# Attention output as one product of 257 columns: the context's low and high halves side by side, a PSUM bank for each head, sums copied out whole

## The chip, the cores and the metric

The kernel runs on the 8 cores of one Trainium2 chip. Each core has 128 of the 1024 tokens and its own copy of weights and context; the cores don't talk to each other. The metric is device time in microseconds of the slowest core. Before the change three runs gave 386.22, 386.3 and 386.5 us, median 386.3.

## The reference, cut to what matters

Two layers over x (1024 tokens x 128): an attention-like part and a mixture of experts in each. The change touches the second layer's cross attention:

```
x = x + L1_xattn(layernorm(x), ctx, ctx)          # ctx: 6404 keys x 128
Q = xn Wq^T + bq ; K = ctx Wk^T + bk ; V = ctx Wv^T + bv     # 16 heads of 64
attn = softmax(Q K^T / 8) ; out = (attn V, heads joined) Wo^T
```

The kernel folds the weight matrices into the queries and the outputs, so that it works on the context itself: for each head, scores are (folded query) . ctx, and what is summed over the keys is exp(score) x [ctx, 1]. The column of ones gives the sum for the softmax, so each head has 128 + 1 = 129 columns of output (AUG). The division by that sum and the folded value and output matrices come after.

## The kernel before, in words

6404 keys are padded to 51 tiles of 128 (KT). 16 heads go in 8 groups of two (GROUPS, PAIR). A step is 4 key tiles, so a group has 13 steps (STEPS), the last of them with 3 tiles; there are 104 steps (TOTAL). A step's scores, 4 tiles x 256 (two heads x 128 tokens), fill one of two PSUM tensors of two banks each (score_ps).

fp32 operands are split in two 16-bit halves, and each product is made from three: high x high, high x low, low x high. For scores these are L634, L635 and L638 (256 columns each, three for each tile). For the output (weigh, L659 to L661) the stationary operand is the weights' half, 128 keys x 128 tokens, and the moving one the context's: ctx_h with the column of ones (129 columns), ctx_l (128), ctx_h again (129), for each tile and head. They sum into pv(g), one bank for a group of two heads; groups take the two banks in turn, so group g+1 sums into one while g's is still being read.

The order of work is written out: each engine runs a loop over turns t, and each kind of work is done for the step t minus its lag. In turn t:

- TensorE: scores(t), then now and then transposes and small products of an ended group (turn_maxima, turn_output, output), then weigh of the step t - 19 (group 0), t - 20 (group 1) or t - 21 (later groups) (WEIGH_LAGS). Scores of a step wait until the maximum of the step before the last has been taken (max_done).
- ScalarE: evacuate_whole(t) (L749) copies scores to a slot of a ring in SBUF; raise_step (L759) is the exp of step t - 16, in place; scale_output (L774) scales an ended group's sums by 1/sum from PSUM.
- VectorE: maximum_whole(t) (L902), which waits for the evacuation (both read the bank); subtract_shift (L944) of step t - 15; invert (L956), the reciprocal of the sums, at the start of a turn; add_output. last_maximum folds a group's maxima at its end.
- GpSimd: rest (L857), the low half of a step's weights, after its exp; every fourth turn from 39 to 71 also the low half of an expert's weights (L1012).

At the group ends one step of lag is added twice, so turns 32 and 46 weigh nothing. In the last group four steps have their low half made on VectorE with a second exp on ScalarE (LATE_RESTS: steps 93, 96, 99, 102). After turn 103 there are no scores; TensorE only weighs. Then comes the expert block (from L1020 on), whose one_hot_first_max has small VectorE operations on 8 columns (L168, L169, L171) while GpSimd splits weights (L1012). keep_warm (L122) issues products that nobody reads.

Of the kernel before, what the change touches and what calls it, by code (L numbers as in the profile page):

```python
# [12 lines left out]
P = 128  # L13
# [20 lines left out]
STEP_W = 2 * BANK  # L34
SLOTS = 23
SHIFT_LAG, EXP_LAG = STEPS + 2, STEPS + 3
# [16 lines left out]
AUG = D + 1  # L53
AUG_W = D + 2
PIECES = 8
# [127 lines left out]
class Operands:  # L183
# [3 lines left out]
    def __init__(self, nc, ctx):  # L187
# [13 lines left out]

        self.ctx_h, self.ctx_l = sb("ctx_h", [P, KT, AUG_W], FP16), sb("ctx_l", [P, KT, D], FP16)
        self.ctx_raw = sb("ctx_raw", [P, KT, D])
# [315 lines left out]
def attention_block(nc, x, ident, ident16, ones, ones16, ops, aw, first, experts):  # L519
# [3 lines left out]
    with ExitStack() as ctx:  # L523
# [6 lines left out]
        row_shift = sb("row_shift", [P, PAIR])  # L530
        diagonal = sb("diagonal", [P, ROWS], BF16)
        inverse, scaled, weighted = sb("inverse_sums", [P, PAIR]), sb("scaled", [P, ROWS]), sb("weighted", [P, ROWS])

# [3 lines left out]
        bank = lambda u: score_ps[u % BANKS // 2][:, u % 2 * BANK:(u % 2 + 1) * BANK]  # L537
        pv = lambda g: pv_ps[:, g % 2 * BANK:(g % 2 + 1) * BANK]
        side = lambda g: side_ps[:, g % 2 * BANK:(g % 2 + 1) * BANK]
# [17 lines left out]
        shift_done, exp_done, rest_done, late_rest, pv_done = (  # L557
            sem(n) for n in ("shift_done", "exp_done", "rest_done", "late_rest", "pv_done"))
        inverted, scaled_ready, out_turned, weighted_ready, out_full, out_added = (
            sem(n) for n in ("inverted", "scaled_ready", "out_turned", "weighted_ready", "out_full", "out_added"))  # L560
# [29 lines left out]
        def _(pe):  # L590
# [50 lines left out]
            def weigh(t, i):  # L641
                g, s = place(t)
                if i == 0:
                    pe.wait_ge(exp_done, t + 1)
                    if t == 0:
                        pe.wait_ge(ones_set, 2)
                        pe.wait_ge(ctx_low, PIECES)
                    if t in LATE_RESTS:
                        pe.wait_ge(late_rest, LATE_RESTS.index(t) + 1)
                    else:  # L650
                        pe.wait_ge(rest_done, t + 1 - len([late for late in LATE_RESTS if late < t]))
                for k in range(2 * i, 2 * i + unit_tiles(2 * s + i)):
                    tile = 4 * s + k
                    for j in range(PAIR):
                        p = slice(k * ROWS + j * TOK, k * ROWS + (j + 1) * TOK)
                        out = pv(g)[:, j * ROWS:j * ROWS + AUG]
                        begin = tile == 0 and j == 0
                        end = tile == KT - 1
                        nc.tensor.matmul(out, high(t)[:, p], ops.ctx_h[:, tile, 0:AUG], start=begin, stop=False, skip_group_check=True)  # L659
                        nc.tensor.matmul(out[:, 0:D], high(t)[:, p], ops.ctx_l[:, tile, :], start=False, stop=False, skip_group_check=True)  # L660
                        last = nc.tensor.matmul(out, low(t)[:, p], ops.ctx_h[:, tile, 0:AUG], start=False, stop=end, skip_group_check=True)  # L661
                if i == units_of(s) - 1:
                    last.then_inc(pv_done, 1)
# [43 lines left out]
            for t in range(TURNS):  # L707
                ended, since = place(t)
                turns = 1 <= ended <= GROUPS and since == TURN_AT
                spreads = 1 <= ended <= GROUPS and since == (LAST_SPREAD_AT if ended == GROUPS else SPREAD_AT)  # L710
                if t < TOTAL:
                    for i in range(units_of(place(t)[1])):
                        scores(t, i)
                        if t in QUERY_AT:
                            (query, key_query)[i](t)
                    if turns:
                        turn_maxima(ended - 1)
# [4 lines left out]
                for w in weighed_at(t):  # L722
                    for i in range(units_of(place(w)[1])):
                        weigh(w, i)
# [5 lines left out]
            output(GROUPS - 1)  # L730
            keep_warm(nc, pv_ps, ones16, 18)

        @block.scalar
        def _(act):
# [26 lines left out]
            def make_diagonal(g):  # L761
# [5 lines left out]
                last.then_inc(diagonal_ready, 1)  # L767

            def scale_output(g):
                act.wait_ge(inverted, g + 1)  # L770
                if g:
                    act.wait_ge(out_turned, g)
                for j in range(PAIR):
                    last = nc.scalar.activation(scaled[:, j * D:(j + 1) * D], pv(g)[:, j * ROWS:j * ROWS + D], ACT.Copy, scale=inverse[:, j:j + 1])  # L774
                last.then_inc(scaled_ready, 1)
# [27 lines left out]
            nc.scalar.activation(ops.table_warmer[:], ones[:, 0:1], ACT.Exp)  # L803
            for t in range(TURNS):
                if t < WHOLE_FROM:
                    evacuate(t, 0)
# [65 lines left out]
        def _(dve):  # L872
# [78 lines left out]
            def invert(g):  # L951
                dve.wait_ge(pv_done, (g + 1) * STEPS)
                if g:
                    dve.wait_ge(scaled_ready, g)
                sums = pv(g).rearrange("p (two r) -> p two r", two=2)[:, :, D]
                nc.vector.reciprocal(inverse[:], sums).then_inc(inverted, 1)  # L956

# [245 lines left out]
```

## Time and profile before

| | |
|---|---|
| median of three runs | 386.3 us |
| the profiled execution's own time | 386.57 us |
| its span, slowest core (7) | 384.8 us |
| spans of the eight cores | 379.2 to 384.8 us |
| busy: TensorE / its weight loads / VectorE / ScalarE / GpSimd | 350.3 / 325.6 / 301.6 / 261.5 / 240.8 us |

The span runs from the first to the last instruction of a core. Busy time is the time in which at least one instruction of an engine was running; the records of pipelined products overlap, so the space between starts, not the duration, tells what one product costs.

### The profile page before, as it was taken

The numbers are of one execution on the slowest core, as the hardware profiler recorded it, in microseconds if no ns is written. First come the engines' busy times: TensorE is split into PE (matmuls) and PEld (weight loads), VectorE is DVE, ScalarE is ACT, GpSimd is POOL, SyncE is SP. The second block draws the span as 40 slices with busy tenths as digits, with TensorE's granted clock in tenths as the row PEclk, the third lists the DMA queues.
The fourth block names the chain that finished last, engine by engine and source line by source line (L and its number), as shares of the span: only waits on it lengthen the run. The fifth ranks groups of instructions, "written<-read, shape, count | busy, mean of one in ns | idle before, by whom it ended". The sixth has DMA issues, their size and how long they took to land. (4 is left out here: it accounts for less than half of the span.)

```text
span 384.8 us, 10384 instructions; the slowest of 8 cores (379.2 to 384.8 us)
## 1 busy us (share of the span) xinstructions
PE 350.3 (91%) x4439; PEld 325.6 (85%) x4439; DVE 301.6 (78%) x412; ACT 261.5 (68%) x352; POOL 240.8 (63%) x156
## 2 busy tenths in 40 slices
PE   1289499987999999999999999999999999798997
PEld 1279487766999989989999999999999999698987
DVE  3762227889999989898989989898999989981553
ACT  3655267767878878786778778777868785982311
POOL 2650589005766767787788787766757677975500
PEclk9999889999999999999999999999999999989999
DMA  7999800600000000000000000000000006600000
GB/s 172 293 324 294 285 13 2 247 0 2 3 2 2 2 3 2 2 2 2 3 2 2 2 2 3 2 2 3 2 2 2 2 2 226 269 2 2 3 2 9
DMA packets 5727, 21.02 MB, mean 55 GB/s; under 512 B 1305, under 2 KB 1714, under 8 KB 5298
## 3 DMA queue, kind: packets, MB, share of 16 engines
q1 hardware_dynamic: 5682, 20.36, 16.3%
q8 instruction: 35, 0.57, 0.6%
q14 instruction: 10, 0.08, 0.1%
HBM read 20.30 MB, written 0.07 MB: 53 GB/s over the span
## 5 line engine op out<-in xcount | busy, mean ns | idle before, releaser
L857 POOL TENSOR_TENSOR score_ring<-score_ring 128x1024 f16<-128x1024 f32 (+1 forms) x100 | 186.0, 1864 | 86.9 <-ACT score_ring L759 86.6
L659 PE MATMUL pv<-ctx_h,score_ring 128*128 128x129 f16 x816 | 144.1, 221 | 0.4 <-POOL score_ring L857 0.3
L661 PE MATMUL pv<-ctx_h,score_ring 128*128 128x129 f16 x816 | 144.1, 220 | 0.0
L660 PE MATMUL pv<-ctx_l,score_ring 128*128 128x128 f16 x816 | 144.0, 219 | 0.0
L944 DVE TENSOR_TENSOR score_ring<-score_ring,side 128x1024 f32<-128x1024 f32 (+1 forms) x104 | 123.0, 1190 | 0.5 <-PE side L675 0.5
L749 ACT ACTIVATE score_ring<-scores 128x1024 f32<-128x1024 f32 (+1 forms) x91 | 91.7, 1007 | 42.4 <-issue 27.3
L759 ACT ACTIVATE score_ring<-score_ring 128x1024 f32<-128x1024 f32 (+1 forms) x104 | 107.2, 1036 | 15.8 <-DVE score_ring L944 14.8
L634 PE MATMUL scores<-region 128*128 128x256 f16 x408 | 111.3, 273 | 3.7 <-DVE running_max L902 2.5
L638 PE MATMUL scores<-region 128*128 128x256 f16 x408 | 111.2, 273 | 0.0
L635 PE MATMUL scores<-region 128*128 128x256 f16 x408 | 111.2, 273 | 0.0
L902 DVE TENSOR_TENSOR running_max<-scores,running_max 128x1024 f32<-128x1024 f32 x77 | 94.1, 1222 | 19.0 <-ACT score_ring L749 16.8
L660 PEld LDWEIGHTS pv<-ctx_l,score_ring 128*128 128x128 bf16 x816 | 80.4, 99 | 0.9
L659 PEld LDWEIGHTS pv<-ctx_h,score_ring 128*128 128x128 bf16 x816 | 80.0, 98 | 1.5 <-ACT score_ring L759 0.5
L661 PEld LDWEIGHTS pv<-ctx_h,score_ring 128*128 128x128 f16 x816 | 79.8, 98 | 0.0
L634 PEld LDWEIGHTS scores<-region 128*128 128x128 f16 x408 | 40.5, 99 | 9.3 <-DVE running_max L902 4.2
L638 PEld LDWEIGHTS scores<-region 128*128 128x128 f16 x408 | 39.9, 98 | 4.6
L635 PEld LDWEIGHTS scores<-region 128*128 128x128 f16 x408 | 39.9, 98 | 3.6
L343 POOL TENSOR_TENSOR region<-score_ring,region 128x896 f16<-128x896 f32 (+2 forms) x8 | 13.6, 1731 | 13.5 <-DVE region L153 7.7
L891 DVE TENSOR_TENSOR running_max<-scores,running_max 128x512 f32<-128x512 f32 x22 | 15.0, 691 | 4.1 <-ACT score_ring L741 4.1
L741 ACT ACTIVATE score_ring<-scores 128x512 f32<-128x512 f32 (+1 forms) x26 | 15.2, 589 | 3.0 <-PE scores L638 2.3
L1102 ACT ACTIVATE score_ring<-up_ps 128x512 f32<-128x512 f32 x9 | 5.4, 597 | 14.9 <-PE up_ps L1074 14.9
L1012 POOL TENSOR_TENSOR region<-region 128x512 f16<-128x512 f32 x9 | 9.1, 1043 | 8.5 <-DVE xT L153 8.5
(183 smaller groups left out, 366.7 us busy)
## 6 DMA issues: line engine op xcount, KB each, us to landing
ctx_raw<-in_up SPq DMA_DIRECT2D x1, 2304.0 KB, 8.8
region<-in_gate SPq DMA_DIRECT2D x1, 2304.0 KB, 10.9
region<-in_down SPq DMA_DIRECT2D x1, 2304.0 KB, 15.2
score_ring<-in_ctxT SPq DMA_DIRECT2D x5, 448.0 KB, 7.0
score_ring<-in_up SPq DMA_DIRECT2D x4, 512.0 KB, 13.4
score_ring<-in_down SPq DMA_DIRECT2D x4, 512.0 KB, 14.5
ctx_raw<-in_ctx_tiles SPq DMA_DIRECT2D x5, 384.0 KB, 15.0
ctx_raw<-in_ctx_tiles SPq DMA_DIRECT2D x3, 448.0 KB, 15.5
```

The lines of the kernel that those rows point to most:

```text
L634: nc.tensor.matmul(out, ops.ctxT_h[:, keys], ops.q_h[:, q], start=True, stop=False)
L635: nc.tensor.matmul(out, ops.ctxT_l[:, keys], ops.q_h[:, q], start=False, stop=False)
L638: last = nc.tensor.matmul(out, ops.ctxT_h[:, keys], ops.q_l[:, q], start=False, stop=True)
L659: nc.tensor.matmul(out, high(t)[:, p], ops.ctx_h[:, tile, 0:AUG], start=begin, stop=False, skip_group_check=True)
L660: nc.tensor.matmul(out[:, 0:D], high(t)[:, p], ops.ctx_l[:, tile, :], start=False, stop=False, skip_group_check=True)
L661: last = nc.tensor.matmul(out, low(t)[:, p], ops.ctx_h[:, tile, 0:AUG], start=False, stop=end, skip_group_check=True)
L741: nc.scalar.activation(slot(t)[:, i * BANK:i * BANK + w], bank(u)[:, 0:w], ACT.Copy).then_inc(evacuated, 1)
L749: nc.scalar.activation(slot(t)[:, 0:w], score_ps[t % 2][:, 0:w], ACT.Copy).then_inc(evacuated, units_of(s))
L759: nc.scalar.activation(slot(t)[:, 0:w], slot(t)[:, 0:w], ACT.Exp, scale=EXP_SCALE).then_inc(exp_done, 1)
L857: nc.gpsimd.tensor_tensor(low(t)[:, 0:w], slot(t)[:, 0:w], high(t)[:, 0:w], ALU.subtract).then_inc(rest_done, 1)
L902: nc.vector.tensor_tensor(running, scores, running, ALU.max).then_inc(max_done, units_of(s))
L944: nc.vector.tensor_tensor(by_tile, by_tile, spread(g).unsqueeze(1).to_broadcast([P, n, ROWS]), ALU.subtract).then_inc(shift_done, 1)
```

## The change

The context's halves come to lie side by side in one tensor, ctx_both: 128 columns of the low half, 128 of the high half and the ones. One product of 257 columns replaces high x high and high x low. Its output is 257 columns wide: the sum over the low half, the sum over the high half, and the softmax sum; the third product (low x high) adds to the last 129 of them. So each head needs a bank, and both banks of pv are in use for each group. The two parts are added after the sums are copied out: ScalarE copies both banks' 257 columns to SBUF (raw, take_raw), VectorE makes the reciprocal and the addition from there (invert), ScalarE scales the result in SBUF. TensorE's first weighing of a group waits for that copy (raw_taken). The weighing of a group's last step is moved ahead of the scores of its turn, as long as there are scores in that turn. The last group keeps its three products and is read from PSUM. The ring has 22 slots instead of 23.

```diff
-SLOTS = 23
+SLOTS = 22
+CTX_W = 2 * D + 2
+STACKED = 2 * D + 1
...
-        self.ctx_h, self.ctx_l = sb("ctx_h", [P, KT, AUG_W], FP16), sb("ctx_l", [P, KT, D], FP16)
+        self.ctx_both = sb("ctx_both", [P, KT, CTX_W], FP16)
+        self.ctx_l, self.ctx_h = self.ctx_both[:, :, 0:D], self.ctx_both[:, :, D:CTX_W]
...
+        raw = sb("raw_out", [P, PAIR, STACKED])
...
-        pv = lambda g: pv_ps[:, g % 2 * BANK:(g % 2 + 1) * BANK]
+        pv = lambda j: pv_ps[:, j * BANK:j * BANK + STACKED]
...
+                if s == 0 and i == 0 and g:
+                    pe.wait_ge(raw_taken, g)
...
-                        out = pv(g)[:, j * ROWS:j * ROWS + AUG]
-                        begin = tile == 0 and j == 0
-                        end = tile == KT - 1
-                        nc.tensor.matmul(out, high(t)[:, p], ops.ctx_h[:, tile, 0:AUG], start=begin, stop=False, skip_group_check=True)
-                        nc.tensor.matmul(out[:, 0:D], high(t)[:, p], ops.ctx_l[:, tile, :], start=False, stop=False, skip_group_check=True)
-                        last = nc.tensor.matmul(out, low(t)[:, p], ops.ctx_h[:, tile, 0:AUG], start=False, stop=end, skip_group_check=True)
+                        both, whole = pv(j), pv(j)[:, D:STACKED]
+                        begin, end = tile == 0, tile == KT - 1
+                        if g < GROUPS - 1:
+                            nc.tensor.matmul(both, high(t)[:, p], ops.ctx_both[:, tile, 0:STACKED], start=begin, stop=False, skip_group_check=True)
+                        else:
+                            nc.tensor.matmul(whole, high(t)[:, p], ops.ctx_h[:, tile, 0:AUG], start=begin, stop=False, skip_group_check=True)
+                            nc.tensor.matmul(whole[:, 0:D], high(t)[:, p], ops.ctx_l[:, tile, :], start=False, stop=False, skip_group_check=True)
+                        last = nc.tensor.matmul(whole, low(t)[:, p], ops.ctx_h[:, tile, 0:AUG], start=False, stop=end, skip_group_check=True)
...
+                ahead = [w for w in weighed_at(t) if place(w)[1] == STEPS - 1 and t < TOTAL]
+                for w in ahead:
+                    for i in range(units_of(STEPS - 1)):
+                        weigh(w, i)
                 if t < TOTAL:
                     for i in range(units_of(place(t)[1])):
                         scores(t, i)
...
                 for w in weighed_at(t):
-                    for i in range(units_of(place(w)[1])):
+                    for i in range(units_of(place(w)[1]) if w not in ahead else 0):
                         weigh(w, i)
...
-            keep_warm(nc, pv_ps, ones16, 18)
+            keep_warm(nc, score_ps[0], ones16, 18)
...
+            def take_raw(g):
+                act.wait_ge(pv_done, (g + 1) * STEPS)
+                if g:
+                    act.wait_ge(inverted, g)
+                nc.scalar.activation(raw[:], pv_ps[:].rearrange("p (two w) -> p two w", two=2)[:, :, 0:STACKED], ACT.Copy).then_inc(raw_taken, 1)
...
-                    last = nc.scalar.activation(scaled[:, j * D:(j + 1) * D], pv(g)[:, j * ROWS:j * ROWS + D], ACT.Copy, scale=inverse[:, j:j + 1])
+                    cut = slice(j * D, (j + 1) * D)
+                    src = scaled[:, cut] if g < GROUPS - 1 else pv(j)[:, D:2 * D]
+                    last = nc.scalar.activation(scaled[:, cut], src, ACT.Copy, scale=inverse[:, j:j + 1])
...
             for t in range(TURNS):
+                for w in weighed_at(t):
+                    if place(w)[1] == STEPS - 1 and place(w)[0] < GROUPS - 1:
+                        take_raw(place(w)[0])
                 if t < WHOLE_FROM:
...
             def invert(g):
-                dve.wait_ge(pv_done, (g + 1) * STEPS)
                 if g:
                     dve.wait_ge(scaled_ready, g)
-                sums = pv(g).rearrange("p (two r) -> p two r", two=2)[:, :, D]
-                nc.vector.reciprocal(inverse[:], sums).then_inc(inverted, 1)
+                if g == GROUPS - 1:
+                    dve.wait_ge(pv_done, (g + 1) * STEPS)
+                    sums = pv_ps[:].rearrange("p (two w) -> p two w", two=2)[:, :, 2 * D]
+                    nc.vector.reciprocal(inverse[:], sums).then_inc(inverted, 1)
+                    return
+                dve.wait_ge(raw_taken, g + 1)
+                nc.vector.reciprocal(inverse[:], raw[:, :, 2 * D])
+                if g:
+                    dve.wait_ge(out_turned, g)
+                nc.vector.tensor_tensor(scaled[:].rearrange("p (two d) -> p two d", two=2), raw[:, :, 0:D], raw[:, :, D:2 * D],
+                                        ALU.add).then_inc(inverted, 1)
```

## Rows read from the trace of the kernel before

**Rows 1.** The page's engines: busy us, share, instructions.
```profile
PE 350.3 (91%) x4439; PEld 325.6 (85%) x4439; DVE 301.6 (78%) x412; ACT 261.5 (68%) x352; POOL 240.8 (63%) x156
```

**Rows 2.** Windows: stretch, us, busy us of each engine, granted clock, DMA.
```profile
203.55:238.47 34.92, 34.92 (x472) 33.18 (x470) 31.81 (x37) 26.73 (x31) 27.93 (x18) 1.00 0.01 2
...
129.09:166.33 37.24, 36.68 (x482) 34.26 (x481) 33.98 (x39) 28.83 (x33) 28.06 (x17) 1.00 0.01 2
```

**Rows 3.** The page's costliest groups: busy, mean ns, idle before and releaser.
```profile
L659 PE MATMUL pv<-ctx_h,score_ring 128*128 128x129 f16 x816 | 144.1, 221 | 0.4 <-POOL score_ring L857 0.3
...
L659 PEld LDWEIGHTS pv<-ctx_h,score_ring 128*128 128x128 bf16 x816 | 80.0, 98 | 1.5 <-ACT score_ring L759 0.5
...
L741 ACT ACTIVATE score_ring<-scores 128x512 f32<-128x512 f32 (+1 forms) x26 | 15.2, 589 | 3.0 <-PE scores L638 2.3
```

**Rows 4.** Timeline of TensorE in the drain: start, duration, instruction.
```profile
349.01 0.22 PE L659 MATMUL pv<-ctx_h,score_ring 128*128 128x129 f16 x1
...
352.92 0.22 PE L659 MATMUL pv<-ctx_h,score_ring 128*128 128x129 f16 x1
```

**Rows 5.** Timeline of TensorE at turns 31 to 33, and at turn 59.
```profile
124.15 0.27 PE L634 MATMUL scores<-region 128*128 128x256 f16 x1
...
125.46 0.22 PE L659 MATMUL pv<-ctx_h,score_ring 128*128 128x129 f16 x1
...
126.48 0.27 PE L634 MATMUL scores<-region 128*128 128x256 f16 x1
...
128.11 0.28 PE L634 MATMUL scores<-region 128*128 128x256 f16 x1 [0.15 <-DVE running_max L902]
...
199.92 0.22 PE L659 MATMUL pv<-ctx_h,score_ring 128*128 128x129 f16 x1
```

**Rows 6.** Timeline of VectorE: turn 31, turns 59 and 60, one of 128x256.
```profile
126.83 1.23 DVE L902 TENSOR_TENSOR running_max<-scores,running_max 128x1024 f32<-128x1024 f32 x1 [0.32 <-ACT score_ring L749]
...
201.28 1.22 DVE L902 TENSOR_TENSOR running_max<-scores,running_max 128x1024 f32<-128x1024 f32 x1 [0.32 <-ACT score_ring L749]
202.43 1.21 DVE L944 TENSOR_TENSOR score_ring<-score_ring,side 128x1024 f32<-128x1024 f32 x1
203.55 0.16 DVE L956 RECIPROCAL inverse_sums<-pv 128x2 f32<-128x2 f32 x1
...
250.44 0.41 DVE L917 TENSOR_TENSOR running_max<-side,running_max 128x256 f32<-128x256 f32 x1
```

**Rows 7.** Timeline of ScalarE at turn 59: evacuation and exp.
```profile
200.17 1.03 ACT L749 ACTIVATE score_ring<-scores 128x1024 f32<-128x1024 f32 x1 [0.70 <-issue]
201.09 1.05 ACT L759 ACTIVATE score_ring<-score_ring 128x1024 f32<-128x1024 f32 x1
```

**Rows 8.** Timeline of GpSimd: turn 59, and the expert block.
```profile
202.21 1.90 POOL L857 TENSOR_TENSOR score_ring<-score_ring 128x1024 f16<-128x1024 f32 x1 [0.77 <-ACT score_ring L759]
...
360.60 5.04 POOL L1012 TENSOR_TENSOR region<-region 128x512 f16<-128x512 f32 x5 [8.49 <-DVE xT L153]
```

**Rows 9.** Timeline of VectorE in the expert block, two inputs in SBUF.
```profile
362.92 0.74 DVE L168 TENSOR_TENSOR gates<-logits,peak 128x8 f32<-128x8 f32 x1
363.70 0.96 DVE L169 TENSOR_TENSOR value<-gates,rank 128x8 f32<-128x8 f32 x1
...
364.89 0.77 DVE L171 TENSOR_TENSOR gates<-value,peak 128x8 f32<-128x8 f32 x1
```

**Rows 10.** Timeline of TensorE in the drain, turns 112 and 114.
```profile
330.96 0.22 PE L659 MATMUL pv<-ctx_h,score_ring 128*128 128x129 f16 x1
...
336.59 0.44 PE L680 MATMUL side<-ident,scaled 128*128 128x128 f32 x2 [2.26 <-ACT scaled L774]
```

**Rows 11.** Timeline of ScalarE in the drain.
```profile
330.35 2.94 ACT L759 ACTIVATE score_ring<-score_ring 128x1024 f32<-128x1024 f32 x3
334.02 1.03 ACT L758 ACTIVATE scores<-score_ring 128x1024 f32<-128x1024 f32 x1 [0.73 <-DVE score_ring L944]
```

**Rows 12.** Windows, core 7: the granted clock is the third number from the end.
```profile
339.00:342.00 3.00, 3.00 (x31) 2.94 (x32) 2.78 (x4) 3.00 (x4) 2.59 (x3) 0.61 0.02 5
```

More of the change, by code:

```diff
@@ L53 @@
 AUG = D + 1
-AUG_W = D + 2
+CTX_W = 2 * D + 2
+STACKED = 2 * D + 1
 PIECES = 8
@@ L558, in attention_block @@
             sem(n) for n in ("shift_done", "exp_done", "rest_done", "late_rest", "pv_done"))
+        raw_taken = sem("raw_out_taken")
         inverted, scaled_ready, out_turned, weighted_ready, out_full, out_added = (
```

## The prediction

> **What bounds the kernel now.** The engine table comes first [rows 1]: TensorE is busy for 91% of the span, VectorE for 78%, the others less. An average hides stages, so the windows come next [rows 2]. Between two "reciprocal" instructions of groups 2 and 3 lie 34.92 us, and TensorE is busy in all 34.92; VectorE has 31.81, some 3.1 us to spare in 13 steps. Between those of groups 0 and 1 lie 37.24 us with 36.68 of TensorE. So from the first weighing (about 99 us) to the last scores (about 319 us) TensorE sets the pace, and two things count: what its stream costs, and each moment in which it waits. Its rates I read from starts, as the durations of pipelined products overlap (221 ns in [rows 3]). In the timeline of the drain [rows 4] the first product of a triple starts at 349.01 and again, 23 triples later, at 352.92: 3.91/23 = 0.170 us a triple (129, 128 and 129 columns), 56.7 ns each. Twelve score products of 256 columns take 125.46 - 124.15 = 1.31 us [rows 5], 109 ns each.
>
> **The saving on TensorE.** 129 and 256 columns differ by 127 columns and 52.5 ns, which is 2.4 columns per ns (granted clock 1.00 in the windows). A product of 257 columns then costs 109 + 0.4 = 109.6 ns, where the two that it replaces took 170 - 56.7 = 113.3. The columns are the same 386 per tile and head; all that goes is one start, 3.7 ns. It goes in 102 pairs of each group of 0 to 6. After the last scores TensorE has another limit (below), so I count six whole groups and five steps of group 6: 6 x 102 + 40 = 652 pairs x 3.7 ns = 2.4 us. The Trainium skill (TensorE: Matmul & The Clock Gate, Back-to-back issue gap) gives a fixed 2.5 ns for each product beside its columns; by that the pair saves 2.5 ns and the sum is 1.6 us, as its 56.25 ns for 129 columns is a little under the 56.7 here. The weight load that goes too (98 ns in the records [rows 3]) buys nothing more: three loads stand in each 170 ns already, so they don't run one by one. Bounds: 1.6 us (only 2.5 ns saved) and 3.3 us (5 ns, one start whose cost all falls away); I take 2.4.
>
> **The moved weighing.** Where a group's last step is weighed (turns 31, 45, 59, 72, 85, 98), its 18 products, now 6 x 0.166 = 1.0 us, come ahead of that turn's scores. TensorE's work is the same, but the scores end 1.0 us later, and ScalarE's evacuation, VectorE's maximum and the scores two turns on hang on them: with two score tensors in PSUM, scores(t+2) wait for the maximum of t.
>
> Turn 31 (group 0): scores(31) start at 124.15, the weighing at 125.46, scores(32) at 126.48; turn 32 weighs nothing, as the lag grows by one step, and scores(33) start only at 128.11, held by the maximum that runs 126.83 to 128.05 [rows 5, 6]. TensorE already waits about 0.3 us here, so nothing hides what is added. After: weighing 124.15 to 125.15, scores(31) to 126.46, scores(32) to 127.77; the maximum starts 1.0 us later, at 127.82, and scores(33) at 129.09. Cost 1.0 us. Turn 45 is built alike: 1.0 us more.
>
> Turn 59 (group 2; 72, 85, 98 repeat it): the old weighing starts at 199.92, so scores(59) started at 198.61. After: weighing to 199.61, scores(59) to 200.92, scores(60) to 202.23, weighing of the next group's first step to 203.56. The evacuation, which started 0.25 us behind the end of the scores at 200.17, now starts at 201.17; the maximum starts 1.11 us behind that [rows 6, 7], at 202.28, and its result is there at 203.55. Scores(61) are due at 203.56: no wait. So the move costs 2 x 1.0 us in all, 0 to 0.1 in each of the others.
>
> **The copy out.** ScalarE's new copy (128x514 from PSUM) is worth 0.6 us by its evacuation of 128x512, 589 ns [rows 3]. The instruction waits for the moved weighing (pv done near 199.8) and ScalarE is busy with an exp until 199.4, so it runs from about 199.85 to 200.4, in a gap; behind it in its queue is the evacuation of scores(59), due at 201.17. TensorE needs the copy at 202.23, 1.8 us later. Cost 0; without that gap 0.6 us at each place. The two scalings read SBUF instead of PSUM, same size: 0 (bound -0.1 to 0.1 us, under VectorE's slack). One ring slot less costs nothing: the evacuation of turn t now waits for the weighing of step t-22, which TensorE issues no later than turn t-1, ahead of the scores(t) for which that evacuation waits anyway.
>
> **The new addition on VectorE.** 128x256; by the row of that size 0.41 us, of which 0.33 to the next start [rows 6]. It stands ahead of the maximum of turn t+1. Unlike every addition and maximum of the loop before, it reads both inputs from SBUF. What such an instruction costs beside a busy GpSimd shows in the expert block [rows 8, 9]: GpSimd runs five operations of 1.0 us without a break from 360.60, ending about 361.6, 362.6, 363.6, 364.6 and 365.6. VectorE's tiny 128x8 operations with two SBUF inputs last 0.74, 0.96 and 0.77 us and end at 363.66, 364.66 and 365.66, each 0.04 us after one of those ends. So it waits for GpSimd's current operation. The Trainium skill says so too (SBUF — State Buffer, Who interferes with whom): a VectorE instruction with two SBUF inputs contends with a GpSimd instruction that reads SBUF. GpSimd reads SBUF in 1.90 us out of 2.67. By a rule without that clause the price is 0.33 us, by the clause 0.33 and the rest of an operation.
>
> How much rest? At turn 59 the exp follows the evacuation by 0.92 us [rows 7]: 202.09 to 203.14; GpSimd's operation started 0.07 behind the exp's end (202.21 [rows 8]): 203.2 to 205.1. VectorE: maximum 202.28, subtraction 203.42, reciprocal 204.57, addition ready at 204.65. It waits 0.4 us and ends at 205.4. The maximum of turn 60 follows, result at 206.67. TensorE has done scores(61) and a weighing by 206.19 and wants it for scores(62): it waits 0.5 us. Without contention 0.1. At turns 31 and 45 the same reckoning gives the addition ready at 130.2 against a GpSimd operation until 130.6, and a wait of 0.4 to 0.5. After it VectorE gains 0.2 us and more on TensorE at each step, so the lag is gone within a turn or two, but TensorE's wait isn't given back. Six places x 0.5 = 3.0 us. Bounds of one place: 0 (addition fits in the slack) and 2.0 (a whole GpSimd operation waited for).
>
> **The drain.** Group 6's weighing isn't moved, and its copy stands in ScalarE's queue behind exp(94) and before exp(95). The record of three exps from 330.35 [rows 11] puts exp(94)'s end at 332.25. TensorE, which started group 7's first step at 330.96, must wait for the copy, until about 332.85: 1.9 us. But it then does two steps (2.7 us) to 335.55 and is still ahead of the output's transpose, which started at 336.59 after 2.26 us of waiting for ScalarE [rows 10]. ScalarE had 0.73 us idle at 334.02, which takes the copy in. Cost 0; if that cover were gone, up to 0.6. The addition ends before scaling is due (335.9). The clock is another matter: after that wait it is granted at 0.61 in 339 to 342 us on core 7 [rows 12], which is partly the 1.2 GHz level, and eight steps take longer by some 1.7 us (3.5 us at half speed). The new pauses are 2.2 and 1.0 us instead of 0.3, 0.5 and 2.4. Whether the clock falls then no row here tells: between -1.7 and 0 us for the slowest core, I take -0.2.
>
> **Sum.** -2.4 + 2.0 + 0.1 + 3.0 - 0.2 = +2.5 us. The profiled execution took 386.57 us (span 384.8 and 1.8 around it), the median is 386.3; the profiled one stands 0.3 above it, so I add to the median: 388.8 us.
>
> **Rivals.**
> - *No contention*: the addition costs 0.33. For it: the rows on contention are of 8 columns only. Against: three ends out of three that fall on GpSimd's. -2.4 + 2.0 + 4 x 0.1 = 0.0; with the clock's part 385.6 to 386.3. Chance 0.17.
> - *The holes are absorbed*: VectorE has 3.1 us spare a group, and if the turns at 31 and 45 catch up, the saving stands alone: 386.3 - 2.4 = 383.9, or 382.2 with the clock kept. Against: TensorE, not VectorE, has to catch up, and it has nothing spare. Chance 0.13.
> - *The addition waits longer* (the other direction from no change, further on my side): GpSimd's next operation gets in first, about 1.5 us at each of six places instead of 0.5: 388.8 + 6 = 394.8. Turns with the weight rests (operations back to back) are open to it, two of the six; those alone give 390.8. Chance 0.12.
> - *The saving isn't there*: 257 columns run at more than 2.4 columns per ns allow. Then +2.4: 391.2. Chance 0.05.
> - My forecast: 0.53.
>
> A measurement of this kernel can tell 0.2%, 0.8 us. Below 385.5: 0.15 (absorbed, part of no contention). 385.5 to 387.1: 0.16. Above: 0.69. The forecast's own range is 386.9 to 390.3 (clock kept on one side, 0.7 a place on the other); for 8 in 10 I take 385.0 to 391.0.
>
> **What would show it.** Right: starts of neighbouring 257-column and 129-column products 0.166 us apart; at six places the maximum two turns on starts 1 us late, and scores after it wait (turns 33 and 47 by 1.3 us in all); the addition's record lasts 0.6 to 1.0 us rather than 0.4 and ends with a GpSimd operation; periods of 35.1 us between the reciprocals of groups 2 to 5 (34.92 - 0.38 + 0.5). Wrong: a period below 34.7, an addition of 0.4 us beside a running GpSimd operation, or a copy that ScalarE starts late with TensorE's first weighing of a group behind it.

## The result and the profile after

The changed kernel takes 390.48 us (390.08 to 391.95, 4 runs) against 386.26 (385.41 to 386.5) of the kernel before: 1.012 of it, 95% interval 1.009 to 1.0151. Slower by 4.2 us, where 2.5 had been forecast. The profiled execution took 390.41 us, span 388.6 on core 7.

The page of the changed kernel, engines (busy us, share, instructions), then groups (busy, mean ns | idle before and its releaser):

```profile
PE 349.1 (90%) x3725; PEld 312.6 (80%) x3725; DVE 307.2 (79%) x419; ACT 266.0 (68%) x359; POOL 241.2 (62%) x156
...
L667 PE MATMUL pv<-ctx_both,score_ring 128*128 128x257 f16 x714 | 128.0, 274 | 0.0
...
L640 PE MATMUL scores<-region 128*128 128x256 f16 x408 | 111.4, 273 | 6.9 <-DVE running_max L928 5.8
```

TensorE issues 714 products less and is busy for 1.2 us less [rows 1], but the span is longer: it waits more. The group of the 257-column products (L667) names no wait for the copy of the sums; scores (L640) wait for maxima.

A measure without the spread of the start is needed, because spans of the cores differ by 5 us before the attention loop has settled. From the first maximum of group 1 to the folding of group 7's maxima (the last scores) lie, on VectorE, kernel before:

```profile
82.43 1.23 DVE L899 COPY running_max<-scores 128x1024 f32<-128x1024 f32 x1
...
319.33 0.70 DVE L913 TENSOR_TENSOR side<-scores,running_max 128x512 f32<-128x512 f32 x1 [0.20 <-DVE x L962]
```

and in the changed kernel:

```profile
80.57 1.23 DVE L925 COPY running_max<-scores 128x1024 f32<-128x1024 f32 x1
...
322.56 0.70 DVE L939 TENSOR_TENSOR side<-scores,running_max 128x512 f32<-128x512 f32 x1 [0.47 <-ACT score_ring L764]
```

236.90 and 241.99 us. I call this the loop stretch; it is the same on all eight cores within 0.06 us in every run below, so a tenth of a microsecond counts in it, where device times spread by one or two. The account for the slowest core: start -1.9 (80.57 against 82.43; chance), loop +5.1, drain to the last reciprocal -0.7, from there to the layer norm +1.0, experts +0.4: together +3.9, spans +3.8. So the change lost 5.1 us in the loop.

The period between two reciprocals, a window of the changed kernel (us, busy us of TensorE, its loads, VectorE, ScalarE, GpSimd, clock):

```profile
240.41:276.12 35.71, 35.12 (x368) 31.48 (x366) 32.42 (x38) 27.55 (x32) 24.25 (x14) 1.00 0.01 2
```

34.92 before [rows 2], 35.7 now (35.69 in the next one), and TensorE, which had no idle time, has 0.6 us of it in each. Where it is, the timeline of TensorE shows, group 3's end, changed kernel:

```profile
242.44 0.28 PE L640 MATMUL scores<-region 128*128 128x256 f16 x1 [0.20 <-DVE running_max L928]
...
246.31 0.27 PE L640 MATMUL scores<-region 128*128 128x256 f16 x1
247.19 0.71 PE L697 MATMUL side<-value_out,weighted 128*128 128x128 f32 x4 [0.40 <-ACT weighted L804]
247.74 0.27 PE L667 MATMUL pv<-ctx_both,score_ring 128*128 128x257 f16 x1
```

By starts, with each product at its usual spacing, the scores wait 0.35 us, where 0.5 had been forecast. The second wait was not forecast: the output product (L697) starts 0.88 us behind the last triple of scores, which takes 0.33; 0.56 us of waiting, and 0.10 us more until the next weighing. It waits for ScalarE's copy of the turned output (weighted, L804), and that copy stands behind an exp which itself starts late, as it waits for VectorE's subtraction:

```profile
245.81 1.06 ACT L774 ACTIVATE score_ring<-score_ring 128x1024 f32<-128x1024 f32 x1 [0.29 <-DVE score_ring L970]
246.77 0.36 ACT L804 ACTIVATE weighted<-side 128x256 f32<-128x256 f32 x1
```

Before, this wait stood at the ends of groups 0 and 1 alone; now it stands at all six. At turns 33 and 47 scores wait 1.33 us, where it was 0.32.

The addition, which reads both inputs from SBUF, beside GpSimd, changed kernel:

```profile
239.08 1.90 POOL L883 TENSOR_TENSOR score_ring<-score_ring 128x1024 f16<-128x1024 f32 x1 [0.76 <-ACT score_ring L774]
...
240.49 0.77 DVE L989 TENSOR_TENSOR scaled<-raw_out 128x256 f32<-128x256 f32 x1
```

GpSimd ends at 240.98, the addition at 241.26, 0.28 after it: 0.77 us in place of 0.41.

The saving itself shows in the starts. After the last scores, group 6's steps run 29 pairs without a pause, changed kernel:

```profile
328.82 0.27 PE L667 MATMUL pv<-ctx_both,score_ring 128*128 128x257 f16 x1
...
333.67 0.27 PE L667 MATMUL pv<-ctx_both,score_ring 128*128 128x257 f16 x1
```

4.85/29 = 0.167 us a pair, against 0.170 a triple before [rows 4]. Over the loop stretch the means of some 570 undisturbed repeats, alike on all eight cores, are 167.7 and 170.1 ns: the merging saves 2.4 ns a pair, not 3.7. A product of 257 columns takes 111 ns to the next start, where 109.6 had been reckoned. All 652 pairs before the last scores lie in the stretch, which makes 1.6 us. The loop can now be added up from its trace: -1.6 + 2 x 1.0 (scores at turns 33 and 47) + 6 x 0.35 (scores behind the addition) + 4 x 0.66 (output) = +5.1 us, as measured.

### The profile page after: what moved, and what is told of

Same layout as the page of the kernel before. It is cut to its first block and busy times, and to the rows that moved or that the text cites. A ratio compares the mean times of both kernels' runs of the same rounds, so it can differ in the third digit from the quotient of the medians.

```text
span 388.6 us, 8976 instructions; the slowest of 8 cores (385.5 to 388.6 us)
## 1 busy us (share of the span) xinstructions
PE 349.1 (90%) x3725; PEld 312.6 (80%) x3725; DVE 307.2 (79%) x419; ACT 266.0 (68%) x359; POOL 241.2 (62%) x156
## 5 line engine op out<-in xcount | busy, mean ns | idle before, releaser
L671 PE MATMUL pv<-ctx_both,score_ring 128*128 128x129 f16 x816 | 141.3, 219 | 0.0
L667 PE MATMUL pv<-ctx_both,score_ring 128*128 128x257 f16 x714 | 128.0, 274 | 0.0
L640 PE MATMUL scores<-region 128*128 128x256 f16 x408 | 111.4, 273 | 6.9 <-DVE running_max L928 5.8
L671 PEld LDWEIGHTS pv<-ctx_both,score_ring 128*128 128x128 f16 x816 | 80.0, 98 | 0.8
L667 PEld LDWEIGHTS pv<-ctx_both,score_ring 128*128 128x128 bf16 x714 | 69.5, 97 | 9.1
L640 PEld LDWEIGHTS scores<-region 128*128 128x128 f16 x408 | 40.4, 99 | 14.9 <-DVE running_max L928 8.7
L669 PE MATMUL pv<-ctx_both,score_ring 128*128 128x129 f16 x102 | 17.6, 219 | 2.2 <-ACT raw_out L788 2.2
L670 PE MATMUL pv<-ctx_both,score_ring 128*128 128x128 f16 x102 | 17.6, 218 | 0.0
```

The lines of the kernel that those rows point to most:

```text
L640: nc.tensor.matmul(out, ops.ctxT_h[:, keys], ops.q_h[:, q], start=True, stop=False)
L667: nc.tensor.matmul(both, high(t)[:, p], ops.ctx_both[:, tile, 0:STACKED], start=begin, stop=False, skip_group_check=True)
L669: nc.tensor.matmul(whole, high(t)[:, p], ops.ctx_h[:, tile, 0:AUG], start=begin, stop=False, skip_group_check=True)
L670: nc.tensor.matmul(whole[:, 0:D], high(t)[:, p], ops.ctx_l[:, tile, :], start=False, stop=False, skip_group_check=True)
L671: last = nc.tensor.matmul(whole, low(t)[:, p], ops.ctx_h[:, tile, 0:AUG], start=False, stop=end, skip_group_check=True)
```

## The experiments

My theory after the result: the loop loses its 5.1 us to the moved weighing, which makes maxima, exps and with them ScalarE's whole queue late, and to the addition. Rivals: the copy out and the single use of the two banks; the addition alone; a product of 257 columns that is slower than thought. Loop stretches are worked out as above from each run's VectorE timeline. Behind each device time stands its ratio to the kernel before, run beside it, with the 95% interval.

**The weighing in its old order (e1).** TensorE weighs a group's last step behind the scores again, and ScalarE's copy out stands behind the evacuation, just ahead of the exp.

```diff
-                ahead = [w for w in weighed_at(t) if place(w)[1] == STEPS - 1 and t < TOTAL]
-                for w in ahead:
-                    for i in range(units_of(STEPS - 1)):
-                        weigh(w, i)
...
-                    for i in range(units_of(place(w)[1]) if w not in ahead else 0):
+                    for i in range(units_of(place(w)[1])):
...
-                for w in weighed_at(t):
-                    if place(w)[1] == STEPS - 1 and place(w)[0] < GROUPS - 1:
-                        take_raw(place(w)[0])
...
+                for w in weighed_at(t):
+                    if place(w)[1] == STEPS - 1 and place(w)[0] < GROUPS - 1:
+                        take_raw(place(w)[0])
                 r = t - EXP_LAG
```

> The changed kernel, but the weighing of a group's last step stays behind its turn's scores, and ScalarE copies the sums out between the evacuation and the exp of that turn. My theory: the move makes the scores, evacuation and maximum late, and through them VectorE and ScalarE, so that scores wait (1.3 us at two places, 0.35 at six) and the output product waits for ScalarE (0.66 us in each of four groups that had no such wait). Without the move all of these but the two old waits of 0.3 and 0.6 us go, and the saving shows: from the second group's first maximum to the last group's last one 235 to 236 us, against 242.0 after and 236.9 before; device time 384 to 386. Rival, that the copy and the single use of the two PSUM banks are what costs (TensorE waits for the copy): then some 0.5 us at each group end stay, as a wait of the first weighing, and the time stays above 388.

Measured: loop stretch 239.14, 2.8 us less than after; device time 388.25 us, 1.007 [1.0036, 1.0104]. The 1.33 us waits are back to 0.34 and the waits of scores in the later groups are gone, so the rival falls: TensorE never waits for the copy in the loop. But two things were wrong. The output's wait stays, 0.46 us in the later groups. And at the ends of groups 0 and 1 scores wait 0.88 us, since the addition now meets a GpSimd operation early; its record is 1.29 us at all six ends:

```profile
126.79 1.90 POOL L879 TENSOR_TENSOR score_ring<-score_ring 128x1024 f16<-128x1024 f32 x1 [1.28 <-ACT score_ring L770]
...
127.68 1.29 DVE L985 TENSOR_TENSOR scaled<-raw_out 128x256 f32<-128x256 f32 x1
```

Again it ends 0.28 us after GpSimd's operation (128.69, 128.97). In the later groups too VectorE doesn't stand still from the addition on until TensorE's output product, and the exp ahead of the turned output's copy waits 0.29 us for its subtraction (L966). So in this trace it is the addition that keeps the output late; no run has the copy without the addition in this order. I had expected 235 to 236.

**Without the addition (e2).** The output is then scaled from the high part of the sums alone; the part from the context's low half is left out in groups 0 to 6.

```diff
-                nc.vector.reciprocal(inverse[:], raw[:, :, 2 * D])
-                if g:
-                    dve.wait_ge(out_turned, g)
-                nc.vector.tensor_tensor(scaled[:].rearrange("p (two d) -> p two d", two=2), raw[:, :, 0:D], raw[:, :, D:2 * D],
-                                        ALU.add).then_inc(inverted, 1)
+                nc.vector.reciprocal(inverse[:], raw[:, :, 2 * D]).then_inc(inverted, 1)
...
-                    src = scaled[:, cut] if g < GROUPS - 1 else pv(j)[:, D:2 * D]
+                    src = raw[:, j, D:2 * D] if g < GROUPS - 1 else pv(j)[:, D:2 * D]
```

> The changed kernel without the addition on VectorE; the sums over the context's low half are left out of the output. My theory: the addition holds VectorE 0.68 us (0.33 of work, the rest behind GpSimd) at each of six places, and the wait of 0.35 us of the scores behind it goes, some of the output's wait too: 2 to 4 us less than after, 386.5 to 388.5. Rival, that the move alone is the cost: within 0.8 us of after (390.5).

Loop stretch 240.44, 1.5 us less than after; device time 388.8 us, 1.0073 [1.0043, 1.0103]. The 0.35 us wait of the scores is gone at all six places (2.1 us), but the output's wait grows from 0.56 to 0.67 us: TensorE comes to it earlier. So the addition costs 1.5 us in this kernel, not the 3.0 of my sum, and less than the 2 to 4 us expected of this run.

**The move alone, in the kernel before (e3).**

```diff
+                ahead = [w for w in weighed_at(t) if place(w)[1] == STEPS - 1 and t < TOTAL]
+                for w in ahead:
+                    for i in range(units_of(STEPS - 1)):
+                        weigh(w, i)
                 if t < TOTAL:
...
-                    for i in range(units_of(place(w)[1])):
+                    for i in range(units_of(place(w)[1]) if w not in ahead else 0):
```

> The kernel before with one edit: the weighing of a group's last step ahead of that turn's scores; three products, two banks in turn, no copy and no addition. By my first sum +2.0 us (1.0 at each of turns 31 and 45), 388.3, and nothing at the other four. If the output's wait comes from the move alone, 0.66 x 4 more: 390 to 391. If the move is harmless and the copy and addition cost it all: 386.3.

Loop stretch 241.33, which is 4.4 us more than before; device time 390.69 us, 1.0112 [1.0068, 1.0155]. The middle of the three cases holds: the move alone brings the output's wait at all six ends, with no copy and no addition in the kernel:

```profile
248.90 0.71 PE L687 MATMUL side<-value_out,weighted 128*128 128x128 f32 x4 [0.40 <-ACT weighted L785]
```

2 x 1.01 + 4 x 0.66 = 4.7 us by the waits, 4.4 measured.

**The turned output's copy first (e4).** In ScalarE's turn the copy of the turned output (take_weighted) goes ahead of the exp (raise_step); TensorE has its input ready well before that exp ends.

```diff
+                for g in groups_out(t, TAKE_AT):
+                    take_weighted(g)
                 r = t - EXP_LAG
                 if 0 <= r < TOTAL:
                     raise_step(r)
...
-                for g in groups_out(t, TAKE_AT):
-                    take_weighted(g)
```

> The changed kernel with one edit on ScalarE: the copy of the turned output (weighted) stands ahead of the turn's exp instead of behind it. My theory: TensorE's output product then finds it ready, and its wait of 0.56 us goes in all six groups of the loop: loop stretch 238 to 239 us against 242.0, device time 387 to 388. Rival, that this wait only takes up time that TensorE would lose at the next scores anyway (VectorE late): no change, 390 to 391.

Loop stretch 238.27, 3.7 us less than after, by this edit alone; device time 385.4 us, 0.9988 [0.9961, 1.0015]. The output product now starts with no wait:

```profile
244.44 0.27 PE L640 MATMUL scores<-region 128*128 128x256 f16 x1
244.77 0.61 PE L697 MATMUL side<-value_out,weighted 128*128 128x128 f32 x4
```

Six times 0.66 is 4.0. The rival, that the next scores would lose this time anyway, falls. The device time came out lower than the 387 to 388 us expected; the loop stretch is as expected.

**Both edits (e5),** that of e1 and that of e4 in the changed kernel.

> The changed kernel with both edits: the last weighing in its old order (ScalarE's copy between evacuation and exp), and the turned output's copy ahead of the exp. My theory: the waits are separate and add up, so the loop stretch (239.14 with the first edit, 238.27 with the second, 241.97 without) comes to 235.5, below the 236.91 of before; device time 383.5 to 385.5. Rival, that both edits only give ScalarE and VectorE the same slack back: 238, and 386.

Loop stretch 235.83, 1.1 us below the kernel before; device time 383.56 us, 0.9933 [0.99, 0.9966]. The gains nearly add up: 2.84 and 3.71 us by themselves, 6.15 together.

**The merging by itself (e6).** The kernel e5, with the product of 257 columns split again in two of 129 and 128, with the same operand loaded:

```diff
-                            nc.tensor.matmul(both, high(t)[:, p], ops.ctx_both[:, tile, 0:STACKED], start=begin, stop=False, skip_group_check=True)
+                            nc.tensor.matmul(whole, high(t)[:, p], ops.ctx_h[:, tile, 0:AUG], start=begin, stop=False, skip_group_check=True)
+                            nc.tensor.matmul(both[:, 0:D], high(t)[:, p], ops.ctx_l[:, tile, :], start=False, stop=False, skip_group_check=True)
```

> The kernel of both edits with the 257-column product split again in two (129 and 128 columns) into the same places; everything else the same. It measures the merging by itself. My forecast of 3.7 ns a pair gives, over the 596 pairs between the second group's first maximum and the last group's last one, a loop stretch 2.2 us longer than with both edits; 2.8 ns, which the two first traces leave over, gives 1.7; 2.5 ns gives 1.5. Rival, that the second weight load costs time of its own: over 3.

Loop stretch 237.84, 2.01 us longer; device time 386.35 us, 1.0017 [0.9986, 1.0048]. The expectation counts 596 pairs, but the stretch holds 652 of them (the first weighing starts 11 us behind its beginning, at 93.5 us on core 7 in the kernel before), so this is 3.1 ns a pair. It isn't what the merging saved in the change, though. The same 29 repeats in this run, with three products:

```profile
325.86 0.22 PE L667 MATMUL pv<-ctx_both,score_ring 128*128 128x129 f16 x1
...
330.81 0.22 PE L667 MATMUL pv<-ctx_both,score_ring 128*128 128x129 f16 x1
```

4.95/29 = 0.171 us: means over the stretch are 170.9 ns a triple here, 170.1 in the kernel before, 167.7 merged. The split form of this run is 0.8 ns a triple slower than that of the kernel before; why is open. Against the kernel before 2.4 ns a pair are saved, 1.6 us in all, and no second gain from the weight load that goes.

**The kernel before, with the copy first (e7).** The edit of e4 alone, in the kernel before.

> The kernel before with one edit: the turned output's copy on ScalarE ahead of the turn's exp. Before, the output product waits 0.56 us at two group ends only. Theory: 1.0 to 1.3 us off the loop stretch (236.91), device time 385 to 386. It shows how much of the gain of both edits has nothing to do with the 257 columns.

Loop stretch 235.55 (1.35 us less than before), device time 383.15 us, 0.9941 [0.9913, 0.9969]. That is more than the 1.0 to 1.3 us expected, and an edit that has nothing to do with the 257 columns gives as much as the best form of them had given up to then.

**The early groups' copy behind the exp (e8).** In the kernel e5. Groups 0 and 1 have a turn without weighing after their last one, so their sums may wait.

```diff
                 for w in weighed_at(t):
-                    if place(w)[1] == STEPS - 1 and place(w)[0] < GROUPS - 1:
+                    if place(w)[1] == STEPS - 1 and place(w)[0] in range(2, GROUPS - 1):
                         take_raw(place(w)[0])
...
                     raise_step(r)
+                for w in weighed_at(t):
+                    if place(w)[1] == STEPS - 1 and place(w)[0] < 2:
+                        take_raw(place(w)[0])
```

> Both edits, and for groups 0 and 1, which have a turn without weighing behind their last one, ScalarE's copy of the sums stands behind the exp instead of ahead of it. With the first edit alone, scores wait 0.88 us two turns after those groups' ends. Theory: ScalarE stands still there until the weighing ends, and its exp and next evacuation come late; then 1.0 to 1.8 us go from the loop stretch of both edits (235.5 if that theory holds), to some 234; device time 382.5 to 384.5. Rival, that the addition ahead of the maximum is what makes these scores wait: no change.

Loop stretch 234.76, 1.07 less; the two waits of 0.88 us are 0.35 now. The addition starts later against GpSimd's operation and its record at these two ends is 0.76 us instead of 1.29, 0.53 us less, as much as the wait lost: so these scores do wait for the addition, as the rival had it, and the edit helps because it moves the addition. Device time 383.19 us, 0.9943 [0.9917, 0.9969].

**The addition behind the maximum (e9).** In the kernel e8, two edits: for groups 0 and 1 VectorE's reciprocal and addition stand behind maximum_whole(t), and in the last group's invert the wait for the last weighing stands ahead of that for the scaling, as in the kernel before.

```diff
                 for g in groups_out(t, 0):
-                    invert(g)
+                    if g >= 2:
+                        invert(g)
...
                     maximum_whole(t)
+                for g in groups_out(t, 0):
+                    if g < 2:
+                        invert(g)
...
+                if g == GROUPS - 1:
+                    dve.wait_ge(pv_done, (g + 1) * STEPS)
                 if g:
                     dve.wait_ge(scaled_ready, g)
                 if g == GROUPS - 1:
-                    dve.wait_ge(pv_done, (g + 1) * STEPS)
```

> e8 with two edits on VectorE: for groups 0 and 1 reciprocal and addition stand behind the turn's maximum instead of ahead of it; and before the last reciprocal VectorE waits for the last weighing first and for ScalarE's earlier scaling second (as before the change), not the other way round. Theory on the first: the addition behind GpSimd is what makes scores wait 0.35 us at these two places still; 0.7 us less, loop stretch 234.1 against 234.76. Theory on the second: the order of the two waits is why the last reciprocal starts 0.70 us after the last product's start and not 0.25 as before; 0.45 us less in the drain (33.37 to 32.9). Rival on the second: no change, the delay is something else.

The first half of this failed: loop stretch 237.84, 3.1 us more; device time 385.49 us, 1.0004 [0.9983, 1.0026]. The addition began just after a GpSimd operation and had to wait for all of it, and TensorE's transpose then waited 1.2 us for the scaling, which waits for the addition:

```profile
127.86 1.90 POOL L882 TENSOR_TENSOR score_ring<-score_ring 128x1024 f16<-128x1024 f32 x1 [0.70 <-ACT score_ring L770]
...
127.90 2.14 DVE L989 TENSOR_TENSOR scaled<-raw_out 128x256 f32<-128x256 f32 x1
```

129.76 and 130.04: 0.28 us apart for the third time. So the record of this addition runs from 0.76 to 2.14 us by where it falls; no run has it without a GpSimd operation beside it.

The second half held: the drain from the last folding to the last reciprocal is 32.93 us on four cores where e8 had 33.37 at best. Beside it on the same chip ran e7's kernel again (e10), for a comparison of the best form of either kernel:

> The kernel before with ScalarE's copy of the turned output ahead of the exp, again, beside e9 on one chip: both share the runs of the kernel before. e9 1.0 to 1.5 us faster (loop 234.1 against 235.55, drain the same or 0.5 longer), if the 257-column product is worth its 2 us once its waits are gone.

Loop stretch 235.55 as in e7, 382.55 us, 0.9916 [0.9893, 0.9939]: faster than e9, against what was expected. To part the two edits of e9:

**The order of two waits alone (e11):** e8's kernel and place of the addition.

```diff
+                if g == GROUPS - 1:
+                    dve.wait_ge(pv_done, (g + 1) * STEPS)
                 if g:
                     dve.wait_ge(scaled_ready, g)
                 if g == GROUPS - 1:
-                    dve.wait_ge(pv_done, (g + 1) * STEPS)
```

> e8 with VectorE's two waits ahead of the last reciprocal in the old order, and nothing else (e9 had this edit and another). If the order of the waits sets the late last reciprocal (0.70 us after the last product's start): 0.25, drain 32.9 against 33.37 of e8, loop 234.76 as there, device time 382 to 383.5. Against it: the run without the addition had the new order and 0.33 us. If it is something else that e9 moved: 0.70 again.

Loop stretch 234.76, drain 32.93 at best, last reciprocal 0.26 us after the start of the last product (0.70 in e8 and after). Device time 381.64 us, 0.9904 [0.9872, 0.9937], the lowest of all and clearly below both kernels compared here; its interval overlaps that of the kernel before with the copy first (e7, e10), from which only the traces tell it apart (loop stretch 234.76 against 235.55, drain at best 32.93 against 32.8). The 0.79 us and the 0.70 that scores wait for the addition in e11 and not in e7 make 1.5 us, the saving of 2.4 ns a pair once more. The edit brings 0.44 us. Why is open: the run without the addition had the new order of waits and 0.33 us nevertheless, so the order is not the whole cause.

TensorE at the end of the last weighing, timeline of e8 (waits in the changed kernel's order), then of e11 (in the order of before):

```profile
351.90 0.44 PE L690 MATMUL side<-ident,scaled 128*128 128x128 f32 x2 [1.36 <-ACT scaled L793]
```

```profile
348.70 0.44 PE L690 MATMUL side<-ident,scaled 128*128 128x128 f32 x2 [0.92 <-ACT scaled L793]
```

## Why the prediction was right, and where it was not

The direction held, and 390.48 us lies in the wide range (385.0 to 391.0) but 0.2 above the forecast's own (386.9 to 390.3). The sum, +2.5, was short of +4.2 because single terms were off and one wait was missing; that it came as near is partly luck, as errors cancelled. No rival named the wait that was missing.

- **The saving**, 2.4 us from 3.7 ns a pair: 2.4 ns against the kernel before, 1.6 us, at the lower bound. The forecast took 109.6 ns for 257 columns from the rate of columns; they take 111. By the Trainium skill (TensorE: Matmul & The Clock Gate, Back-to-back issue gap) each product has a fixed 2.5 ns beside its columns. The saving agrees with it, the single product less well: by that rule, an estimate, 257 columns take 109.6 ns, and 111 were measured. The rival of a slower product of 257 columns held in part: a third of the forecast saving is missing.
- **The moved weighing**, +2.1 us: this is the step that failed. The waits of scores came as worked out (1.33 against 0.32 at turns 33 and 47; none in the later groups beyond the addition's). But I followed the delay only along evacuation, maximum and scores, and wrote that each of the other four places costs 0 to 0.1. The same delay goes on through VectorE: the late maximum makes its subtractions late, ScalarE's exps wait for them (0.61, 0.47 and 0.29 us in group 3's end), and only behind the last of these exps stands the copy of the turned output, for which TensorE's output product waits: 0.66 us in each of four groups that had no such wait. The move alone cost 4.4 us. The two waits at groups 0 and 1 in the trace before could have told it.
- **The copy out**, 0: right in the loop. TensorE never waits for it there, and ScalarE takes it up in a gap (235.67, its wait for the weighing 0.32 us). It isn't quite free: with no addition in either kernel the output's wait is 0.67 us with the copy (e2) and 0.56 without (e3). The two scalings, now from SBUF, start 0.29 us apart in e2, not 0.25 as in e3, and TensorE comes a little earlier; that these two make the difference is not shown by a run of its own.
- **The addition**, 3.0 us: the mechanism was right, the size too large. It lasts 0.76 to 0.77 us in six places, as forecast (0.6 to 1.0, ending with a GpSimd operation), and scores wait 0.35 behind it, 2.1 us in all. But taking it out gave 1.5 us, not 3.0: I charged 0.5 a place, and did not see that TensorE, once early, waits at the output product instead. The Trainium skill's rule (SBUF — State Buffer, Who interferes with whom), a VectorE instruction with two SBUF inputs contends with a GpSimd instruction that reads SBUF, is what the trace shows at 256 columns too: in each of the eight kernels that have it, the addition ends 0.28 us behind GpSimd's operation.
- **The drain**: TensorE waits 2.35 us for group 6's copy at turn 112 (1.9 forecast), and the transpose comes 17.27 us after the last folding, as before (17.26): hidden, as forecast. The last reciprocal, 0.44 us late, was not.
- **The clock**, -0.2: on core 7 it is 1.00 from 339 to 357 us and not down to 0.61 any more. Before, seven cores took 34.4 to 34.7 us from the last folding to the last reciprocal and core 3, at 1.00 all that time, 33.4; in the changed kernel all take 33.9 to 34.0, of which 0.44 is the late reciprocal. So this term was about -1.1 us on the slowest core. But the clock is granted at 0.50 (the 1.2 GHz level) on core 0 in 357 to 360 us, and below 1.00 there on four other cores, after the longer wait at the last scaling. From the last reciprocal to the layer norm then pass 4.5 to 4.8 us instead of 3.8. Changed kernel, core 0:

```profile
357.00:360.00 3.00, 2.70 (x27) 2.46 (x25) 0.88 (x4) 0.12 (x1) 0.00 (x0) 0.50 0.00 0
```

Errors partly cancelled. For the loop the forecast was +2.7: the wait left out (+2.6) and the saving set too high (+0.8) stand against the waits set too high behind the addition (-0.9), which gives the 5.1 measured. Behind the loop the clock gave 0.9 us more than forecast before the last reciprocal, and the late reciprocal (0.44) and the lower clock behind it (1.0 and 0.4 on core 7) took more than that back. The forecast period of 35.1 us between reciprocals was 35.7 (34.92 - 0.24 + 0.35 + 0.66), and this is the row that shows the miss first.

## What to carry to other kernels

A late producer reaches its consumer by every queue it passes, not only by the shortest chain: when a step is moved, list for each engine what stands behind the delayed instruction, down to the small ones of an ended group, and who waits for those. Here one small copy of 0.4 us stood in the wrong place of a queue; moving it ahead of a 1 us exp gave 3.7 of the 5.1 us that the change had lost in the loop, and 1.35 us in the kernel before. And a merged product saves one start (2.4 ns here) only if nothing else that comes with it makes the bounding engine wait; kept in the old order, with its sums copied out in gaps, it brought the loop to 234.76 us against 235.55 without it.

## What the runs showed of the hardware

- A VectorE addition of 128x256 with both inputs in SBUF ends 0.28 us after the GpSimd operation that runs when it starts (128x1024 in SBUF, 1.90 us), whether it began 0.49, 1.01 or 1.86 us ahead of that end (records of 0.77, 1.29 and 2.14 us).
- 257 columns into one bank run nearly at the pace of 256: 111 ns to the next start, against 109. Pairs of 257 and 129 columns start 167.7 ns apart, triples of 129, 128 and 129 columns 170.1 in the kernel before and 170.9 in e6, at a granted clock of 1.00.
- The last reciprocal started 0.70, 0.33 or 0.26 us after the start of the last product, in kernels that differ in the order of two waits and in an addition far ahead of it. The cause is open.
- Kernels in which TensorE waited 1.34 to 1.36 us for the last scaling (after, e1, e4, e5, e6, e8) took over 4.0 us from the last reciprocal to the layer norm on 15 of 48 cores; those in which it waited 0.92 to 0.99 us (before, e2, e3, e7, e9, e10, e11) on none of 56, always 3.8. That the wait brings the clock down there fits these counts; no run varied it alone beside e8 and e11, and in e8, as in e6, it was none of eight.
